# Transfers of SyncE's queue in another order, and one fold fewer, in a two-layer graph attention kernel

### Which function is being tuned?

```python
h = jnp.maximum(_layernorm(x, axis=-1), 0.0)
x = x + _L0_gnn_ref(h, adj, ...)      # scores*HD**-0.5 + beta*adj, -9e15 where adj == 0, softmax, @ v
h = jnp.maximum(_layernorm(x, axis=-1), 0.0)
x = x + _L1_gnn_ref(h, adj, adj, ...) # scores*D**-0.5 + 2*adj, rows of all zeros give 0, softmax, @ v, @ Wo.T + bo
```

### What was edited?

`stack` is issued in two halves (heads 0 and 1, then 2 and 3), and `leave` stands between them. In layer one `place` of group 0 now stands ahead of the store of the graph before. In layer two the load of x moves from ahead of the adjacency's load to behind the second half of `stack`, ahead of `place` of group 0; the steps at which GpSimd adds the row bias there are shifted. The last of three folds is dropped, so that VectorE's sum reads 64 columns for each row in place of 32.

```diff
-ROW_BIAS_STEPS = ((22, 23, 24, 25), (13, 17, 21, 29))
+ROW_BIAS_STEPS = ((22, 23, 24, 25), (15, 17, 21, 25))
...
-            def stack(g, grp):
+            def stack(g, grp, heads):
...
-                for j in range(GH):
+                for j in heads:
...
-                if not first:
-                    if done.exists():
-                        store_x(done)
-                    if due.exists():
-                        load_x(due)
+                if not first and done.exists():
+                    store_x(done)
                 if g.next().exists():
                     load_adj(g.next())
                 if g.exists():
-                    stack(g, 1)
+                    stack(g, 1, (0, 1))
                     leave(g, 0)
+                    stack(g, 1, (2, 3))
+                if not first and due.exists():
+                    load_x(due)
+                if g.exists():
+                    place(g, 0)
                 if first and done.exists():
                     store_x(done)
+                if first and g.exists():
+                    load_x(g)
                 if g.exists():
-                    place(g, 0)
-                    if first:
-                        load_x(g)
-                    stack(g, 2)
+                    stack(g, 2, (0, 1))
                     leave(g, 1)
+                    stack(g, 2, (2, 3))
                     place(g, 1)
                 if g.next().exists():
-                    stack(g.next(), 0)
+                    stack(g.next(), 0, (0, 1))
                 if g.exists():
                     leave(g, 2)
+                if g.next().exists():
+                    stack(g.next(), 0, (2, 3))
+                if g.exists():
                     place(g, 2)
...
-                    for level, w in enumerate((N // 4, N // 8, N // 16)):
+                    for level, w in enumerate((N // 4, N // 8)):
...
-                            nc.vector.tensor_reduce(total[:, of.slot(), u, :], halves[:, u % 2, :, 0:N // 16], AX.X,
+                            nc.vector.tensor_reduce(total[:, of.slot(), u, :], halves[:, u % 2, :, 0:N // 8], AX.X,
```

More of the change, by code:

```diff
@@ L471, in job @@
                     store_x(g.prev())
-            walk(sp, lambda g: stack(g, 0), job)
+            walk(sp, lambda g: stack(g, 0, range(GH)), job)
             for t in range(T):
@@ L550, in total_of @@
                     pool.wait_ge(halved, g.count(STEPS, n + 1))
-                    for level, w in enumerate((N // 4, N // 8, N // 16)):
+                    for level, w in enumerate((N // 4, N // 8)):
                         nc.gpsimd.tensor_tensor(halves[:, u % 2, :, 0:w], halves[:, u % 2, :, 0:w],
                                                 halves[:, u % 2, :, w:2 * w], ALU.add).then_inc(folded, 1)
-                        pool.wait_ge(folded, g.count(3 * H, 3 * u + level + 1))
+                        pool.wait_ge(folded, g.count(2 * H, 2 * u + level + 1))
             def head(g):
@@ L828, in job @@
                             of, u = at[0], at[1] // T
-                            dve.wait_ge(folded, of.count(3 * H, 3 * u + 3))
-                            nc.vector.tensor_reduce(total[:, of.slot(), u, :], halves[:, u % 2, :, 0:N // 16], AX.X,
+                            dve.wait_ge(folded, of.count(2 * H, 2 * u + 2))
+                            nc.vector.tensor_reduce(total[:, of.slot(), u, :], halves[:, u % 2, :, 0:N // 8], AX.X,
                                                     ALU.add).then_inc(total_done, 1)
```

### What does the profiler show before the change?

How to read it: one execution, slowest core, us unless ns; L and a number is a source line. 1 busy time by engine, 2 the same in 40 slices (tenths; PEclk the granted TensorE clock), 3 DMA queues, 4 the chain that set the end, 5 groups by cost and what they waited for, 6 DMA issues and landing times.

```text
span 2668.2 us, 49801 instructions
## 1 busy us (share of the span) xinstructions
PE 2308.7 (87%) x13632; PEld 1573.1 (59%) x13632; DVE 1953.0 (73%) x5048; ACT 1921.1 (72%) x4568; POOL 1564.0 (59%) x2014
## 2 busy tenths in 40 slices
PE   6988888988888888888589898999989988988997
PEld 4655555655555555555356666666656666666665
DVE  5766767776777776767577788777878778777785
ACT  5767777877777777777567677776777777777774
POOL 5323333333333233331178889888888889788896
PEclk9989999999999999989799999999999999999998
DMA  6676686676677666676456666666766667656754
GB/s 175 180 186 166 178 216 183 171 193 165 176 200 202 168 188 157 175 198 174 132 158 190 178 190 165 162 192 171 196 166 164 173 185 195 171 149 171 190 164 122
DMA packets 237920, 469.41 MB, mean 176 GB/s; under 512 B 33872, under 2 KB 86096, under 8 KB 225360
## 3 DMA queue, kind: packets, MB, share of 16 engines
q1 hardware_dynamic: 237648, 466.23, 64.8%
HBM read 189.27 MB, written 125.83 MB: 118 GB/s over the span
## 4 chain that ended last, share of the span: by engine, by line
DMA 14%; SPq 12%; PE 11%; issue 4%; DVE 4%; ACT 3%; POOL 2%; DVEq 0%; POOLq 0%; ACTq 0%
SPq L400 9%; DMA squares_dram<-pt 7%; DMA pt<-squares_dram 5%; PE m_ps L885 4%; PE t_ps L990 2%; PE o_ps L943 2%; PE s_ps L974 2%; DMA out_dram<-x 2%; SPq L418 2%; DVE masked L869 1%; DVE pt L851 1%; POOL halves L547 1%; POOL halves L552 1%; ACT probs L670 1%; DVE qk_parts L714 1%
## 5 line engine op out<-in xcount | busy, mean ns | idle before, releaser
L670 ACT ACTIVATE probs<-masked,neg_max 128x512 f32<-128x512 f32 x1536 | 1106.4, 721 | 431.7 <-DVE neg_max L869 424.1
L869 DVE CUSTOM_DVE_ANT_0 masked<-s_ps,bias 128x512 f32<-128x512 f32 x1536 | 1038.3, 680 | 468.9 <-PE s_ps L974 437.5
L990 PE MATMUL t_ps<-ident,probs 128*128 128x128 f32 x4608 | 721.9, 279 | 68.6 <-ACT probs L670 61.3
L990 PEld LDWEIGHTS t_ps<-ident,probs 128*128 128x128 f32 x4608 | 540.5, 141 | 378.7 <-ACT probs L670 242.2
L974 PE MATMUL s_ps<-qk_stack 96*128 96x512 f32 x1536 | 683.3, 447 | 8.9 <-DVE neg_max L869 8.5
L943 PE MATMUL o_ps<-pt,v_sb 128*32 128x512 f32 x3072 | 453.0, 665 | 229.1 <-DMA pt<-squares_dram 226.6
L547 POOL TENSOR_TENSOR halves<-masked 128x256 f32<-128x256 f32 x768 | 548.7, 734 | 158.4 <-DVE neg_max L869 125.7
L658 ACT ACTIVATE pt<-t_ps 128x512 f32<-128x512 f32 x816 | 483.1, 592 | 109.7 <-PE t_ps L990 102.6
L552 POOL TENSOR_TENSOR halves<-halves 128x512 f32<-128x512 f32 (+2 forms) x576 | 475.5, 826 | 45.2
L538 POOL TENSOR_TENSOR x<-x,update 128x512 f32<-128x512 f32 x48 | 61.6, 1284 | 548.2 <-DVE update L809 548.2
L974 PEld LDWEIGHTS s_ps<-qk_stack 96*128 96x128 f32 x1536 | 300.2, 197 | 128.5 <-issue 56.4
(11 more groups left out here) (77 smaller groups left out, 3080.7 us busy)
## 6 DMA issues: line engine op xcount, KB each, us to landing
qk_stack<-qk_parts SPq DMA_DIRECT2D x1152, 128.0 KB, 2.7
squares_dram<-pt SPq DMA_DIRECT2D x96, 1024.0 KB, 4.6
pt<-squares_dram SPq DMA_DIRECT2D x384, 256.0 KB, 5.3
bias<-in_adj_dram SPq DMA_DIRECT2D x32, 1024.0 KB, 10.3
x_next<-in_x_dram SPq DMA_DIRECT2D x64, 192.0 KB, 6.3
x<-in_x_dram SPq DMA_DIRECT2D x64, 192.0 KB, 6.7
between_dram<-x SPq DMA_DIRECT2D x64, 192.0 KB, 2.1
x_next<-between_dram SPq DMA_DIRECT2D x64, 192.0 KB, 6.2
```

Source lines behind the costliest of these rows:

```text
L670: nc.scalar.activation(probs[:, n % 4, :], masked[:, n % 4, :], ACT.Exp, bias=neg_max[:, g.slot(), u, t:t + 1], scale=-1.0, accum_out=sums ...
L869: nc.vector.tensor_tensor_reduce(out=masked[:, n % 4, :], in0=s_ps[:, n % 2, :], in1=bias[:, g.slot(), t, :], scale=negate, scalar=BIG, op ...
L990: last = nc.tensor.transpose(t_ps[:, m % T_BANKS, c * P:(c + 1) * P], probs[:, n % 4, c * P:(c + 1) * P], ident[:])
```

### How fast was the old version?

| | |
|---|---|
| Time, median of 3 runs | 2679.23 us (2668.26 to 2679.39) |
| Profiled execution | 2669.95 us, span 2668.2 us |
| Busy: TensorE, VectorE, ScalarE, GpSimd | 2308.7 (87%), 1953.0 (73%), 1921.1 (72%), 1564.0 (59%) us |
| TensorE's granted clock, mean | 0.936 of full speed |
| Chain that ended last | DMA 14%, SyncE's queue 12%, TensorE 11% |
| TensorE waiting for `place`, 60 to 1320 us (layer one) | 132.8 us in 31 waits |
| The same, 1340 to 2640 us (layer two) | 93.9 us in 34 waits |
| SyncE waiting at the store of x for the updates of layer one | 160.2 us in 16 waits |
| Smallest fold, 128x128 on GpSimd, and the sum on VectorE | 458 ns and 279 ns, 191 each in 1340 to 2640 us |

### Faster or slower?

Change in run time: -8.1%.

The changed kernel took 2456.37 us (2453.1 to 2458.09), the kernel before 2673.74 us (the three runs above and a fourth): a ratio of 0.9192, with a 95% interval of 0.9152 to 0.9231. That is 217 us faster, where some 125 us (2552 us, at best 2490) were predicted.

A forecast was written before the change was run, and what follows sets the result against it. TensorE, busy 87% of the span, was taken to set the pace. Waits shrink by some 110 us in layer one and 70 in layer two, 180 together; about 70%, some 125 us, reaches the end: 2552 us, range 2490 to 2635.

The forecast's parts named there:

- TensorE's wait for the blocks that come back from DRAM: Whole kernel: the largest of TensorE's waits, 226.6 us in 65 waits; the stall starves VectorE and ScalarE behind it.
- the sum: Both layers: some 110 of 133 us of waits go in layer one, 70 of 94 in layer two, 180 us together.
- about 70% of that: End of the kernel: share of the 180 us that arrives, some 125 us, as engines behind TensorE become the next limit.
- the delay at the store of x: Layer one, group 0: put ahead of the store, the fetch can start some 7 us sooner, which covers the waits.
- about 4 us a group: Every group, both layers: blocks leave before the stack's second half; 12 issues took 9.56 us, half is worth about 4 us.
- the load of x, now just ahead of the fetch: Layer two: it may share the DMA engines with the fetch, so crowding can take part of the gain.
- The fold: GpSimd loses 458 ns for each head, VectorE gains perhaps 130 ns; small, and neither is the bound.
- The slower side: Layer two: load of x cancels the earlier departure, waits stay, VectorE's sums add 25 us: 2704 us; slower by over 0.5%: 0.05.

### Why was the prediction right in its direction and little over half as large as the gain?

**The cause.** The prediction named TensorE's wait for the blocks that come back from DRAM, 226.6 us in 65 waits, as what the change removes. That was right, and it is nearly the whole cause: with the old order of transfers kept and only this wait taken away (the first head weighed with another block already in SBUF), the kernel took 2471.72 us instead of 2674.24, 202.5 us of the 217 us. The changed kernel waits 15.5 us for the blocks and took 2456.37 us.

**The step that failed: the sum had no term for the slower work behind each stall.** The prediction took 110 us of wait in layer one and 70 in layer two, 180 us together, and let about 70% of that reach the end, some 125 us. (From 2679 us that gives 2554 us; the 2552 us stated is 2 us less.) The accounts of TensorE in the two profiles are:

| | before | after | difference |
|---|---|---|---|
| wait for the blocks | 226.6 | 15.5 | -211.1 |
| its other idle time | 132.9 | 181.9 | +49.0 |
| busy | 2308.7 | 2256.4 | -52.3 |
| span | 2668.2 | 2453.8 | -214.4 |

The term that the sum lacked is the largest part of the miss: TensorE's own work became 52 us shorter (2308.7 to 2256.4 us) with the same instructions. The weighing matmuls alone went from 453.0 to 407.9 us. That the stalls were its cause is shown by the kernel in which only the wait was taken away: there TensorE's work is 47 us shorter, with all transfers still made in the old order. The other two terms were nearer. The removed wait was 211 us, not 180, and 162 us of it, 77% and not 70%, stayed as idle time saved; the rest came back as other waits, 34 us of them for ScalarE's probabilities (61.3 to 95.3 us). With 211 x 0.77 + 52 the sum is 214 us, the measured difference of the spans; of the 88 us that separate it from 180 x 0.7, 52 are the missing term, 24 the longer wait and 12 the larger share.

**The clock in the rows.** Before, after a wait of 6.69 us, the granted clock was 0.55 for the next 4 us and eight weighing matmuls took 1.93 us; at the full clock they took 1.07 us. Over the whole kernel, the clock records of the trace have TensorE at the lower level for 341 us before and for 106 us after, idle time included. Before, 448 of the 3072 weighing matmuls began at that level; after, none did. An estimate from these rows, 56 sets of eight at 0.86 us more each, gives 48 us, beside the 45.1 us by which these matmuls became shorter. The prediction gave the clock no term, although the page showed a mean of 0.936 with TensorE 87% busy. The Trainium skill says in "TensorE: Matmul & The Clock Gate", section "What's actually happening", that "the default state is throttled, and activity releases the throttle". The trace agrees in direction: 1.00 ahead of the stall, 0.55 behind it, 1.00 again once TensorE had worked.

**Layer one.** The prediction put the delay at the store of x, which waits for the last update and held up the fetch of the blocks behind it. Right: with the store moved behind the fetch (and the load of x moved in layer two), but the stack whole, layer one's wait for the blocks fell from 132.8 to 41.2 us; with only the stack in halves it stayed at 108.0 us. With both, 119.7 us of wait went, where 110 us were expected. The Trainium skill, "DMA: Bandwidth & Descriptors", section "Anatomy of one DMA — SWDGE (gpsimd) path", says that any semaphore wait of a DMA takes place on the issuing sequencer. The trace agrees, here for transfers that SyncE issues: in one graph of the kernel with only the stack in halves the store was issued at 523.97 us and the fetch only behind it at 527.04, 15.5 us after the blocks had been sent out.

**Layer two.** The prediction gave about 4 us a group to sending the blocks out between the two halves of the stack, and feared that the load of x, now just ahead of the fetch, would take part of it back; it expected 70 of 94 us of wait to go. Here 91.5 us went, and with only the stack in halves 88.7 us, 93.9 to 5.2 us. In one graph each, the fetch does stand later behind the way out than before (8.0 us against 7.4 us), as feared, but the way out starts 4.4 us after the stack's start instead of 9.7, and the blocks mostly land before TensorE asks. With only the load of x moved (and the store in layer one), 54.1 us of the wait stayed, so the load's place was the smaller part. With both and three folds 2.5 us are left; layer two is then 10 us shorter than with the halves alone (1270.9 against 1280.8 us), of which the blocks' wait explains 2.7 us. The rest was not traced.

**The fold.** The prediction held that neither GpSimd's folds nor VectorE's sums are the bound. For the kernel before nothing speaks against it (GpSimd 2% and VectorE 4% of the chain that ended last). With the order changed and the third fold kept, the kernel took 2466.38 us, without that fold 2456.37 us. The 10 us are within the measurement's uncertainty, so what the fold is worth stays open.

**The slower side.** The prediction's way to a slower kernel (the load of x eats the gain, and longer sums cost 25 us) did not happen. The sums did take 25 us more of VectorE than in the same order with three folds (54.0 to 79.2 us), as estimated, but TensorE's waits for VectorE stayed small (16.0 us for the masked rows and 13.5 us for the turned ones).

### What carries over to other kernels?

When a transfer's way out and back is awaited by the busiest engine, look at what stands ahead of each issue on the queue: a store that waits for late work, and a run of a dozen issues (9.56 us in one graph here), both delay it. Two delays of the same transfer need not add up: in layer two the stack in halves shortened the wait by 88.7 us, the load's new place by 39.8 us, and both together by 91.4 us. Price a stall of TensorE by its length and by the slower work behind it: here 211 us less of waits took 52 us of busy time along. Read the granted clock behind the stalls before you give the sum a discount for other engines.

### What was not expected of the hardware?

TensorE's busy time for the same 13632 matmuls followed its waits for the blocks: 2308.7 us with 226.6 us of waits, 2282.1 with 113.1 (the stack in halves alone), 2273.4 with 95.3 (the moves alone), 2260.5 with 16.3 (both, three folds), 2256.4 with 15.5 (the changed kernel), and 2261.4 with none. Against the last, that is 0.21, 0.18 and 0.13 us of slower work for each us of stall in the first three; the differences among the last three, up to 5 us, show how far such figures scatter. So the gain came out near 0.9 us for each us of wait removed (202.5 us for 226.6 us), although other engines took part of the idle time back.
